# Causal attention steps: second pass over four banks, first pass head by head over three single banks

## The chip, the cores and the metric

One core of one Trainium2 chip runs the whole program. The time is that of the device in microseconds, from launch to end, and smaller is better. TensorE (PE in the profile) multiplies matrices into PSUM, an accumulator memory of eight banks of 512 fp32 numbers for each of 128 partitions. VectorE (DVE) and ScalarE (ACT) read the banks. GpSimd (POOL) masks, and the queue of SyncE (SP) starts the transfers. The engines run beside each other, each takes its own instructions in order, and they meet only at semaphores.

## The reference, cut to what matters

The reference is a stack of four attention layers, each followed by a mixture of experts, on an input of 4 batches x 1024 positions x 128 features (16 heads of 8). Attention 1 and attention 4 are causal, and they are the ones that the change touches:

```python
scores = jnp.einsum('bhqd,bhkd->bhqk', q, k) / sqrt(d)
causal = jnp.tril(jnp.ones((T, T), dtype=bool))
scores = jnp.where(causal[None, None], scores, -jnp.inf)
attn = jax.nn.softmax(scores, axis=-1)
out = jnp.einsum('bhqk,bhkd->bhqd', attn, v)
```

Attention 4 turns q and k by their positions first (rope) and is otherwise the same. Attention 2 (decay) and attention 3 (sparse) use the same function `attend` with tables, and the edits leave their code as it was.

## The kernel before, in words

`attend` goes through 16 steps, one for each batch and each group of four heads (G x B = 4 x 4). A step makes the softmax of its four heads in two passes, and the passes of neighbouring steps are laid over each other: while step n does its second pass, the first pass of step n+1 runs in the gaps.

**First pass** (`first_scores` on PE, L857 to L876; `maxima` on DVE, L1022 to L1030). It finds the maximum of every query row. A tile is a block of 128 queries of one head against up to 512 keys. For one head there are 12 tiles: blocks i = 0 to 3 have one of width 128, 256, 384, 512; blocks i = 4 to 7 have one of 512 and then one of 128, 256, 384, 512. The eight tiles that touch the diagonal ("edge" tiles, in the code `edge`) need their last 128 columns masked; that is a second matmul of an identity with a triangle (`ident_b`, `tri`, L874), added into the same bank. A score matmul uses 64 of the array's 128 rows (heads 0 and 1 lie in rows 0 to 63, heads 2 and 3 in rows 64 to 127), the mask matmul uses all 128. Before, two heads that lie in different halves go together (`who = range(2)`): two score matmuls into two neighbouring banks, on an edge tile two masks, and one DVE reduction over both banks. So a step has 24 pairs, `M_BANKS = (0, 2)` gives two places for a pair (banks 0 and 1, banks 2 and 3), and PE may fill one place while DVE reads the other (L860).

**Second pass** (`second_scores`, L896 to L915; exp on ACT, L1005; mask on POOL, L1096; `values`, L882 to L894). It goes through 12 units, blocks of 128 keys against up to 512 queries, of widths 512, 384, 256, 128, 512, 512, 384, 256, 128, 512, 512, 512. Each unit has four score matmuls (in two pairs of heads, `PER = 2`), four exps, and eight short matmul instructions that sum the values into bank 7. Scores have three banks (4, 5, 6), so a pair may be written when only one exp of the pair before it is still to come (L950).

**The order on PE** is written out in `body` (L932 to L974). For each slot (a unit and one of its two pairs): wait for the exps, two second-pass scores, and then the first-pass tiles that a small planner puts in this slot by width (`slot_end`, L677 to L683). `values` of unit u-1 come behind the second slot of unit u. First-pass tiles lie in the first 20 slots (units 0 to 9); `PRE` of them come ahead of the first slot. Behind them the four slots of units 10 and 11 follow, with DVE's `negate` (L1043), PE's `turn_maxima` (L880), ACT's `copy_row` (L983) and a small store that hands the maxima to the next step, and then `values` of units 10 and 11. The first pass of step 0 stands alone ahead of the 16 steps, and step 15 has no first pass beside it.

Of the kernel before, what the change touches and what calls it, by code (L numbers as in the profile page):

```python
# [77 lines left out]
def hybrid_program(nc, t, out):  # L78
    ctx = ExitStack()
    with ctx:  # L80
# [543 lines left out]
        def attend(cfg):  # L624
# [13 lines left out]
            def pair_of(h):  # L638
                return h % 2
# [23 lines left out]

            who = range(2) if causal else HEADS
            parts = [(h, i, m, min(CH, (T if full else P * (i + 1)) - CH * m))
# [5 lines left out]
            wide = [(CH - q0) * (3 if far[u] else 1) for u, (I, j, q0) in enumerate(units[:UM]) for k in range(PER)]  # L671
            PRE = 9 if adds else 2 if causal else 3

# [20 lines left out]
            with ExitStack() as mem:  # L694
# [35 lines left out]

                S_BANKS, M_BANKS, O_BANK = ((4, 5, 6), (0, 2), 7) if causal else ((0, 1, 2, 3), (4, 5, 6), 7)
                NM, NS = len(M_BANKS), len(S_BANKS)
# [123 lines left out]
                def _(pe):  # L856
                    def first_scores(b, it, some):  # L857
                        for n in some:
                            h, i, m, width = parts[n]
                            pe.wait_ge(*m_taken(it * NP + max(0, n - NM + 1)))  # L860
                            base = M_BANKS[n % NM]
                            if not causal:
                                nc.tensor.matmul(bank[base][:, 0:width], QA[b][rows_of(h), pair_of(h), i * P:(i + 1) * P],  # L863
                                                 KA[b][rows_of(h), pair_of(h), m * CH:m * CH + width], start=True,
                                                 stop=True).then_inc(m_scores.sem, 1)
                                continue
                            edge = P * (i + 1) <= CH * (m + 1)
                            for s in range(2):
                                rows = slice(HALF * s, HALF * s + HALF)
                                ins = nc.tensor.matmul(bank[base + s][:, 0:width], QA[b][rows, h, i * P:(i + 1) * P],  # L870
                                                       KA[b][rows, h, m * CH:m * CH + width], start=True, stop=True)
                            if edge:
                                for s in range(2):
                                    ins = nc.tensor.matmul(bank[base + s][:, width - P:width], ident_b[:], tri[:],  # L874
                                                           start=False, stop=True, skip_group_check=True)
                            ins.then_inc(m_scores.sem, 1)  # L876
# [55 lines left out]
                    def body(g, b, last):  # L932
# [14 lines left out]
                        for k, (u, x) in enumerate(slots):  # L947
                            if causal:

                                pe.wait_ge(*exped(max(0, score_number(it, u, 2 * x) - 1)))  # L950
                                second_scores(g, b, it, u, 2 * x)
                                second_scores(g, b, it, u, 2 * x + 1)
                            else:
                                pe.wait_ge(*exped(max(0, score_number(it, u, x) - NS + 1)))
                                second_scores(g, b, it, u, x)
# [59 lines left out]
                def _(v):  # L1015
# [6 lines left out]
                    def maxima(g, it, some):  # L1022
                        for n in some:
                            h, i, m, width = parts[n]
                            base = M_BANKS[n % NM]
                            if causal:
                                v.wait_ge(*m_scores(it * NP + n + 1))
                                nc.vector.tensor_reduce(mx[:, h::2, i, m], psum[:, base:base + 2, 0:width], AX.X,  # L1028
                                                        ALU.max).then_inc(m_taken.sem, 1)
                                continue  # L1030
# [598 lines left out]
```

## Time and profile before

| what | us |
|---|---|
| time, median of 3 runs | 4566.33 |
| lowest and highest of them | 4555.86, 4569.5 |
| time of the profiled execution | 4555.16 |
| its span, first to last instruction | 4553.1 |
| PE busy | 3294.2 (72%) |
| DVE busy | 3129.2 (69%) |
| ACT busy | 2077.0 (46%) |
| POOL busy | 300.4 (7%) |

The profiled execution lies 11.2 us (0.25%) below the median of the runs, and 2.06 us of its time lie outside its span. The two causal attentions fill about 170 to 716 us and 3755 to 4306 us of the span. A row of the timeline gives the start, the length from the first start to the last end of a run of like instructions, the engine, the line, and their number. A matmul's length holds its pipeline, so the time that PE gives to it is read from the start of it to the start of the next one. PEclk is the granted clock of TensorE as a share of full speed; it has two levels, 1.0 (2.4 GHz) and 0.5 (1.2 GHz), and a value between is a mean over a stretch.

### The profile page before, as it was taken

What the parts mean: (1) busy time and instruction counts of PE and PEld (TensorE: products, weight loads), DVE (VectorE), ACT (ScalarE), POOL (GpSimd) and SP (SyncE); (2) the same over time, 40 slices, a digit from 0 to 9 for tenths busy, and PEclk for the clock granted to TensorE, in tenths of its full rate; (3) what the DMA queues carried; (4) which work ended last, traced back from release to release, by engine and by line L of the source; (5) the groups of instructions that cost most, each with busy time, mean ns of one, the idle gap of its engine ahead of it and who ended that gap; (6) DMA issues with size and microseconds to landing.
All of it is one profiled execution on the core that took longest, in us unless ns stands there. A gap on an engine that the chain in (4) does not pass through costs nothing. (4 is left out here: it accounts for less than half of the span.)

```text
span 4553.1 us, 64114 instructions
## 1 busy us (share of the span) xinstructions
PE 3294.2 (72%) x19421; PEld 1205.1 (26%) x19533; DVE 3129.2 (69%) x7977; ACT 2077.0 (46%) x4223; POOL 300.4 (7%) x361
## 2 busy tenths in 40 slices
PE   2588885932688788878859468888867756888677
PEld 1222223621111111111136212222215521222155
DVE  5567763555788888888746578888875556776454
ACT  2277672323255454545533335445442214767522
POOL 1011111014000000000000000000000011111100
PEclk9699995966699999999979778888887977999879
DMA  2211102935221211211020220111110021111100
GB/s 53 71 35 35 40 14 58 250 107 133 72 63 28 82 42 49 65 49 34 17 54 0 59 83 21 58 42 39 33 41 18 21 55 49 36 40 31 45 14 18
DMA packets 129005, 233.69 MB, mean 51 GB/s; under 512 B 31086, under 2 KB 81838, under 8 KB 125390
## 3 DMA queue, kind: packets, MB, share of 16 engines
q1 hardware_dynamic: 128736, 230.39, 19.2%
q8 instruction: 134, 2.20, 0.2%
q14 instruction: 135, 1.11, 0.1%
HBM read 168.76 MB, written 82.99 MB: 55 GB/s over the span
## 5 line engine op out<-in xcount | busy, mean ns | idle before, releaser
L1005 ACT ACTIVATE Ex<-bank 128x512 f32<-128x512 f32 (+3 forms) x3328 | 1575.4, 524 | 1140.3 <-PE bank L921 528.4
L1034 DVE CUSTOM_DVE_ANT_0 waste<-bank,tab_m 128x512 bf16<-128x512 f32 (+3 forms) x1792 | 1051.1, 627 | 155.4 <-PE bank L863 114.7
L1028 DVE TENSOR_REDUCE mx<-bank 128x2 f32<-128x1024 f32 (+3 forms) x768 | 707.8, 956 | 305.5 <-PE bank L874 237.8
L863 PE MATMUL bank<-KA,QA 64*128 64x512 bf16 (+3 forms) x1792 | 641.7, 398 | 221.9 <-DVE mx L1034 134.5
L891 PE MATMUL bank<-Ex,Vt 128*9 128x512 f32 (+3 forms) x6656 | 783.1, 544 | 18.4 <-ACT Ex L1005 17.6
L1069 DVE TENSOR_TENSOR bank<-bank,tab_e 128x512 f32<-128x512 f32 (+1 forms) x1088 | 648.4, 624 | 195.3 <-PE bank L906 176.0
L906 PE MATMUL bank<-QA,KA 64*128 64x512 bf16 (+3 forms) x2816 | 629.1, 357 | 157.1 <-ACT Ex L1005 132.4
L1480 DVE SCALAR_TENSOR_TENSOR x_sb<-bank,weight,x_sb 128x128 f32 x1088 | 307.6, 345 | 274.1 <-PE bank L1396 272.3
L906 PEld LDWEIGHTS bank<-QA,KA 64*128 64x128 bf16 x2816 | 168.2, 94 | 710.7 <-ACT Ex L1005 641.0
L870 PE MATMUL bank<-KA,QA 64*128 64x512 bf16 (+3 forms) x1536 | 261.4, 345 | 123.4 <-DVE mx L1028 68.8
L1396 PEld LDWEIGHTS bank<-w_down,h 128*128 128x128 f32 x2176 | 284.9, 194 | 185.7 <-issue 114.2
L356 PE MATMUL bank<-ident,xn 128*128 128x128 f32 x288 | 75.3, 413 | 357.1 <-DVE xn L344 352.1
L1396 PE MATMUL bank<-w_down,h 128*128 128x128 f32 x2176 | 297.3, 281 | 49.3 <-DVE h L1473 33.4
L863 PEld LDWEIGHTS bank<-KA,QA 64*128 64x128 bf16 x1792 | 157.6, 95 | 599.7 <-DVE mx L1034 445.4
L1414 PE MATMUL bank<-xT,w_up 128*128 x512 | 274.1, 630 | 38.8 <-PEq L1221 29.5
L921 PE MATMUL bank<-lows,pick 64*128 64x512 bf16 x512 | 206.0, 403 | 124.0 <-DVE bank L1069 98.2
L1096 POOL TENSOR_SCALAR_AFFINE_SELECT Ex<-Ex 128x512 f32<-128x512 f32 x256 | 163.1, 637 | 1000.3 <-ACT Ex L1005 1000.3
L906 PE MATMUL bank<-QF,KF 128*128 128x512 bf16 x448 | 185.0, 413 | 10.5 <-ACT Ex L1005 5.5
L1194 POOL TENSOR_TENSOR x_sb<-x_sb,b_o 128x1024 f32<-128x1024 f32 x12 | 29.6, 2502 | 2128.5 <-DMA b_o<-in_bo 2128.5
L891 PEld LDWEIGHTS bank<-Ex,Vt 128*9 128x9 f32 x6656 | 100.3, 89 | 240.4 <-ACT Ex L1005 112.1
L356 PEld LDWEIGHTS bank<-ident,xn 128*128 128x128 f32 x288 | 54.1, 226 | 371.6 <-issue 249.0
L1449 ACT ACTIVATE h<-bank,b_up 128x512 f32<-128x512 f32 x128 | 87.2, 687 | 142.8 <-PE bank L1414 142.7
(155 smaller groups left out, 2445.2 us busy)
## 6 DMA issues: line engine op xcount, KB each, us to landing
q_d<-split SPq DMA_DIRECT2D x128, 96.0 KB, 1.8
k_d<-split SPq DMA_DIRECT2D x128, 96.0 KB, 1.9
QA<-q_d SPq DMA_DIRECT2D x128, 96.0 KB
KA<-k_d SPq DMA_DIRECT2D x128, 96.0 KB
Vt<-V_sb SPq DMA_DIRECT2D x64, 144.0 KB
ol_d<-Ov SPq DMA_DIRECT2D x512, 18.0 KB
QA<-q_d SPq DMA_DIRECT2D x128, 64.0 KB
KA<-k_d SPq DMA_DIRECT2D x128, 64.0 KB
```

The costliest lines, as they stand in the source:

```text
L863: nc.tensor.matmul(bank[base][:, 0:width], QA[b][rows_of(h), pair_of(h), i * P:(i + 1) * P], KA[b][rows_of(h), pair_of(h), m * CH:m * CH + ...
L870: ins = nc.tensor.matmul(bank[base + s][:, 0:width], QA[b][rows, h, i * P:(i + 1) * P], KA[b][rows, h, m * CH:m * CH + width], start=True, ...
L891: ins = nc.tensor.matmul(bank[O_BANK][32 * h:32 * h + VW, q0:CH], Vt[b][:, j, h * VW:(h + 1) * VW], Ex[:, u % 2, h, 0:CH - q0], start=firs ...
L906: ins = nc.tensor.matmul(dst, K[:, j * P:(j + 1) * P], Q[:, I * CH + q0:(I + 1) * CH], start=True, stop=not by_pe)
L921: nc.tensor.matmul(score_bank(it, u, x), pick[rows_of(h), :], lows[it % 2][rows_of(h), pair_of(h), I * CH:(I + 1) * CH], start=False, stop ...
L1005: nc.scalar.activation(Ex[:, u % 2, h, 0:CH - q0], score_bank(it, u, x)[:, 0:CH - q0], ACT.Exp).then_inc(exped.sem, 1)
L1028: nc.vector.tensor_reduce(mx[:, h::2, i, m], psum[:, base:base + 2, 0:width], AX.X, ALU.max).then_inc(m_taken.sem, 1)
L1034: nc.vector.tensor_tensor_reduce(out=waste[:, n % 2, 0:width], in0=bank[base][:, 0:width], in1=tab_m[g % 2][:, h, c0:c0 + width], scale=1. ...
L1069: nc.vector.tensor_tensor(s, s, tab_e[:, h, c0:c0 + CH - q0], ALU.mult if full else ALU.add).then_inc(biased.sem, 1)
L1396: ins = nc.tensor.matmul(bank[Y_BANKS[d % 2]][:, k * P:(k + 1) * P], h[:, d % 2, k * P:(k + 1) * P], w_down[:, e, :], start=True, stop=True)
L1414: nc.tensor.matmul(bank[H_BANKS[e % 2]][:], w_up[:, e, :], moving, start=True, stop=True).then_inc(up.sem, 1)
L1480: nc.vector.scalar_tensor_tensor(out=x_c[k], in0=bank[Y_BANKS[d % 2]][:, k * P:(k + 1) * P].unsqueeze(1), scalar=weight[:, bass.ds(c * TPC ...
```

## The change

For the causal attentions alone:

- The second pass gets four banks (0 to 3) where it had three, and PE waits for the exps with one more still open: `score_number(it, u, 2 * x + 1) - NS + 1`, so that all exps but the last two must be over, where it was all but the last one.
- The first pass gets three single banks (4, 5, 6) where it had two places of two banks. It goes head by head, in the order 0, 2, 1, 3, with 48 tiles in a step where it had 24 pairs.
- On an edge tile the mask comes directly behind the tile's own score matmul, where it was two score matmuls and then two masks.
- DVE makes 48 reductions of up to 512 columns where it made 24 of up to 2 x 512.
- `PRE` is 3 tiles where it was 2 pairs. The planner spreads the other 45 tiles by the same rule over the same 20 slots.

```diff
-            who = range(2) if causal else HEADS
+            who = HEADS
-            PRE = 9 if adds else 2 if causal else 3
+            PRE = 9 if adds else 3
-                S_BANKS, M_BANKS, O_BANK = ((4, 5, 6), (0, 2), 7) if causal else ((0, 1, 2, 3), (4, 5, 6), 7)
+                S_BANKS, M_BANKS, O_BANK = (0, 1, 2, 3), (4, 5, 6), 7
...
-                            edge = P * (i + 1) <= CH * (m + 1)
-                            for s in range(2):
-                                rows = slice(HALF * s, HALF * s + HALF)
-                                ins = nc.tensor.matmul(bank[base + s][:, 0:width], QA[b][rows, h, i * P:(i + 1) * P],
-                                                       KA[b][rows, h, m * CH:m * CH + width], start=True, stop=True)
+                            edge = causal and P * (i + 1) <= CH * (m + 1)
+                            ins = nc.tensor.matmul(bank[base][:, 0:width], QA[b][rows_of(h), pair_of(h), i * P:(i + 1) * P],
+                                                   KA[b][rows_of(h), pair_of(h), m * CH:m * CH + width], start=True, stop=True)
                             if edge:
-                                for s in range(2):
-                                    ins = nc.tensor.matmul(bank[base + s][:, width - P:width], ident_b[:], tri[:],
-                                                           start=False, stop=True, skip_group_check=True)
+                                ins = nc.tensor.matmul(bank[base][:, width - P:width], ident_b[:], tri[:],
+                                                       start=False, stop=True, skip_group_check=True)
                             ins.then_inc(m_scores.sem, 1)
...
-                                pe.wait_ge(*exped(max(0, score_number(it, u, 2 * x) - 1)))
+                                pe.wait_ge(*exped(max(0, score_number(it, u, 2 * x + 1) - NS + 1)))
...
-                                nc.vector.tensor_reduce(mx[:, h::2, i, m], psum[:, base:base + 2, 0:width], AX.X,
+                                nc.vector.tensor_reduce(mx[:, h, i, m:m + 1], bank[base][:, 0:width], AX.X,
                                                         ALU.max).then_inc(m_taken.sem, 1)
```

The wait ahead of each tile is unchanged in form (L860): tile n waits until tile n - NM has been read, and NM is now 3 single tiles where it was 2 pairs.

## Rows read from the trace of the kernel before

**Rows 1.** The page: busy time of the engines over the whole span.
```profile
PE 3294.2 (72%) x19421; PEld 1205.1 (26%) x19533; DVE 3129.2 (69%) x7977; ACT 2077.0 (46%) x4223; POOL 300.4 (7%) x361
```

**Rows 2.** Windows: lone first pass, 15 overlapped steps, last step, of the first causal attention.
```profile
core 0: us, PE busy (x) PEld busy (x) DVE busy (x) ACT busy (x) POOL busy (x), PEclk, DMA share, GB/s
170.00:202.30 32.30, 16.84 (x80) 4.65 (x80) 21.88 (x25) 0.00 (x0) 0.00 (x0) 0.50 0.36 108
202.30:674.30 472.00, 384.78 (x3355) 105.46 (x3355) 335.57 (x375) 330.65 (x761) 76.46 (x120) 0.98 0.12 30
674.30:716.00 41.70, 29.69 (x169) 4.66 (x165) 0.00 (x0) 24.96 (x57) 5.10 (x8) 0.62 0.03 6
```

**Rows 3.** One line, L1043 (DVE's `negate`), in the second causal attention: first and last.
```profile
L1043 DVE TENSOR_REDUCE nmax<-mx x16: 219/220/221, 3794.4 to 4265.7; 128x32 f32<-128x64 f32 x16
```

**Rows 4.** Groups by form of the reductions, 202.3 to 674.3: busy, mean ns, idle before.
```profile
L1028 DVE TENSOR_REDUCE mx<-bank 128x2 f32<-128x1024 f32 x180 | 216.6, 1223 | 46.5 <-PE bank L870 30.4 <-PE bank L874 13.7
...
L1028 DVE TENSOR_REDUCE mx<-bank 128x2 f32<-128x256 f32 x60 | 24.8, 424 | 74.3 <-PE bank L874 74.1
```

**Rows 5.** Timeline of DVE in one step: two reductions back to back, and the step's boundary.
```profile
339.74 2.36 DVE L1028 TENSOR_REDUCE mx<-bank 128x2 f32<-128x1024 f32 x2 [0.40 <-PE bank L874]
...
364.74 0.43 DVE L1028 TENSOR_REDUCE mx<-bank 128x2 f32<-128x256 f32 x1 [4.95 <-PE bank L874]
```

**Rows 6.** Timeline of PE in the same step: start, length, line, count, idle before.
```profile
333.04 0.23 PE L870 MATMUL bank<-KA,QA 64*128 64x128 bf16 x2
333.21 0.29 PE L874 MATMUL bank<-tri,ident_b 128*128 128x128 bf16 x2
333.42 0.23 PE L870 MATMUL bank<-KA,QA 64*128 64x128 bf16 x2
...
337.31 0.34 PE L906 MATMUL bank<-QA,KA 64*128 64x384 bf16 x2 [0.58 <-ACT Ex L1005]
337.48 0.38 PE L870 MATMUL bank<-KA,QA 64*128 64x512 bf16 x2
337.79 0.28 PE L874 MATMUL bank<-tri,ident_b 128*128 128x128 bf16 x2
338.01 1.04 PE L891 MATMUL bank<-Ex,Vt 128*9 128x512 f32 x8
338.99 0.28 PE L906 MATMUL bank<-QA,KA 64*128 64x256 bf16 x2
...
357.49 0.28 PE L874 MATMUL bank<-tri,ident_b 128*128 128x128 bf16 x2
357.71 0.41 PE L891 MATMUL bank<-Ex,Vt 128*9 128x128 f32 x8
358.05 0.39 PE L906 MATMUL bank<-QA,KA 64*128 64x512 bf16 x2
359.12 0.39 PE L906 MATMUL bank<-QA,KA 64*128 64x512 bf16 x2 [0.69 <-ACT Ex L1005]
359.44 1.05 PE L891 MATMUL bank<-Ex,Vt 128*9 128x512 f32 x8
...
364.25 0.23 PE L870 MATMUL bank<-KA,QA 64*128 64x128 bf16 x2
```

**Rows 7.** Who waited for whom, 333.05 to 357.65: us in total, times, longest.
```profile
PEld bank L906 <- ACT Ex L1005: 9.2, 15, 1.0
...
PEld bank L870 <- DVE mx L1028: 3.5, 6, 1.2
```

**Rows 8.** Timeline of ACT in the same step: the four exps of unit 11.
```profile
361.06 2.16 ACT L1005 ACTIVATE Ex<-bank 128x512 f32<-128x512 f32 x4
```

**Rows 9.** Timeline of PE in the lone first pass: an edge pair of 512.
```profile
182.64 0.61 PE L870 MATMUL bank<-KA,QA 64*128 64x512 bf16 x2 [0.29 <-DVE mx L1028]
183.18 0.40 PE L874 MATMUL bank<-tri,ident_b 128*128 128x128 bf16 x2
183.51 0.61 PE L870 MATMUL bank<-KA,QA 64*128 64x512 bf16 x2
```

More of the change, by code:

```diff
@@ L861, in first_scores @@
                             base = M_BANKS[n % NM]
[L862 to L866, printed above, removed]
-                            edge = P * (i + 1) <= CH * (m + 1)
-                            for s in range(2):
-                                rows = slice(HALF * s, HALF * s + HALF)
-                                ins = nc.tensor.matmul(bank[base + s][:, 0:width], QA[b][rows, h, i * P:(i + 1) * P],
-                                                       KA[b][rows, h, m * CH:m * CH + width], start=True, stop=True)
+                            edge = causal and P * (i + 1) <= CH * (m + 1)
+                            ins = nc.tensor.matmul(bank[base][:, 0:width], QA[b][rows_of(h), pair_of(h), i * P:(i + 1) * P],
+                                                   KA[b][rows_of(h), pair_of(h), m * CH:m * CH + width], start=True, stop=True)
                             if edge:
-                                for s in range(2):
-                                    ins = nc.tensor.matmul(bank[base + s][:, width - P:width], ident_b[:], tri[:],
-                                                           start=False, stop=True, skip_group_check=True)
+                                ins = nc.tensor.matmul(bank[base][:, width - P:width], ident_b[:], tri[:],
+                                                       start=False, stop=True, skip_group_check=True)
                             ins.then_inc(m_scores.sem, 1)
```

## Prediction

> **What bounds the kernel now.** The page comes first [rows 1]: no engine is busy over the whole span, so shares of the whole say little, and the two causal attentions have to be read alone. The windows by stage [rows 2] cut the first of them into a lone first pass (32 us, clock 0.50), 15 steps with both passes, and a last step with the second pass alone. The 15 steps take 472.0 us, 31.5 each, at a granted clock of 0.98, nearly all at the upper level of 2.4 GHz. The second causal attention has the same length: its `negate` runs from 3794.4 to 4265.7 [rows 3], 471.3 us for 15 steps. So 30 steps of 31.5 us carry nearly all that the change can move. Per step DVE is busy 335.57/15 = 22.4 us, ACT 22.0 and PE 25.7 [rows 2]: nobody is full, and the step is set by engines that hand work to each other in order.
>
> I then read one step that the clock left alone, from its first tile at 333.04 to the first tile of the next at 364.25 [rows 6]: 31.2 us. It has two parts. The working part goes from the first tile to the last mask at 357.49, 24.45 us; all first-pass tiles lie in it. The boundary goes from there to 364.25, 6.76 us: two units of exps and values and the hand-over of the maxima, in which DVE stands idle for 4.95 us [rows 5]. In the working part PE waits for ACT and for DVE (its score loads 9.2 us, its first-pass loads 3.5 us, waits of loads that may run beside a matmul) [rows 7].
>
> **PE's own work in the working part, before.** I take the time from the start of one instruction group to the start of the next, where no wait stands between [rows 6]:
> - A pair of second-pass scores, 384 wide: 337.48 - 337.31 = 0.17. It goes with the width: 0.23 for 512, 0.12 for 256, 0.07 for 128. The 20 pairs cost 8 x 0.23 + 4 x (0.17 + 0.12 + 0.07) = 3.3 us. Two heads in different halves of the array cost as much as one.
> - Values: 0.98 for 512 (338.01 to 338.99), 0.34 for 128 (357.71 to 358.05), by interpolation 0.77 and 0.55. Units 0 to 7 lie inside: 3 x 0.98 + 2 x 0.77 + 2 x 0.55 + 0.34 = 5.9, and 0.5 more for the switch described next, 6.4 us.
> - A switch between half-array and full-array matmuls. From a pair of 512 to its mask it is 0.31 (337.48 to 337.79), where 512 columns at 2.4 GHz are 0.21; from 128 wide it is 0.17 (333.04 to 333.21), where the columns are 0.05; from scores to values 0.32 (359.12 to 359.44). So each switch costs about 0.1 us beyond the columns.
> - From the first of two masks to what follows is 0.21 to 0.22 (333.21 to 333.42, 337.79 to 338.01, 357.49 to 357.71), of which the second mask takes about 0.06 (two in 0.29, where one is 0.23 as for any 128-wide one). A lone mask thus costs 0.15, a switch again included.
> - An edge pair costs 0.17 + 0.21 = 0.38 at 128 and 0.31 + 0.22 = 0.53 at 512, on average 0.455; 16 of them 7.3 us. A plain pair is 0.22, 8 of them 1.8 us.
>
> Together 3.3 + 6.4 + 7.3 + 1.8 = 18.8 us, less 0.2 behind the last mask's start: 18.6 of 24.45. PE loses 5.9 us to waits here.
>
> **Head by head with the mask behind each tile (the large term).** Each edge tile now makes both switches alone, where a pair shared them. One tile costs 0.17 + 0.15 = 0.32 at 128 and 0.31 + 0.15 = 0.46 at 512, on average 0.39; 32 of them are 12.4 us where there were 7.3: +5.1 us. The 16 plain tiles cost 1.8 us if two still find free banks together, and 16 x 0.22 = 3.5 if none do: 0 to +1.7. PE's work becomes 23.7 to 25.4 us, and only 5.9 us of waiting were there to cover it. What the row shows is the 0.31 from score to mask, and the sum goes by it. The Trainium skill ("TensorE: Matmul & The Clock Gate", "Step-by-step: what each phase is for") says that weights are loaded ahead of a running matmul when the row groups don't conflict or a background buffer takes them, so that the next load hides. By that the switch would be free and the change would come out faster; the rows of this trace show the load standing open (0.31 against 0.21). It is rival 1.
>
> **DVE's reductions.** Durations are 1223 ns for 1024 columns and 424 for 256 [rows 4]: 1.04 ns a column and 0.16 fixed. Two of 1024 back to back take 2.36 [rows 5], so the second costs 1.14, and about 0.08 of the fixed part is hidden. 18,432 columns a step give 19.2 us, with 24 x 0.08 in all 21.1 before and with 48 x 0.08 23.0 after: +1.9 us; where a reduction stands alone its fixed cost is 0.16, so the other end is +3.8. I take 1.9, since the walk below has DVE mostly in a queue. DVE needs at least 0.5 (first tile) + 23.0 - 1.8 (the last three tiles) = 21.7 us before the last tile can be written. That is under PE's 23.7, so PE is the bound and DVE follows closely.
>
> **Four score banks, three single banks.** The waits of scores for exps go, save few: a pair now needs only the exps of the pair before the last. ACT needs 2.16 us for a unit of 512 [rows 8], and between two slots PE now has more than that half of work. A tile may be written when the third before it has been read, which leaves DVE up to two tiles (1.2 us at 512, 0.4 at 128), about the cover of one pair before. Values of 0.98 us still go past that cover. Bounds: none of the 5.9 us left, or all.
>
> **Walk through one step.** I set the starts down, slot by slot, with the planner's new order (3 tiles ahead, then 5, 3, 2, 2, 1, 2, 0, 1, 5, 3, 4, 3, 2, 2, 2, 1, 1, 0, 3, 3), the costs above, 0.25 from a mask to its reduction, 0.42 from a score to its exp, and 0.06 from a read bank to PE. Slot 0 starts at 0.94 us, unit 1 at 4.4, unit 4 at 10.5, unit 5 at 13.6, unit 6 at 18.0, unit 7 at 20.8, unit 9 at 24.0, the last mask at 26.9. Waits for exps are gone except at the masked 256-wide units (0.2 each, POOL's mask). PE waits for DVE in units 4, 5 and 9, about 2 us in all. DVE ends at 28.6 with `negate`, behind it `turn_maxima` at 28.9 is not held up, and ACT's eight exps of units 10 and 11 lead the boundary as they do now: 6.5 us for 6.76. The step is 33.4 us against 31.2: **+2.2 us, times 30 is +66 us.**
>
> **The ends.** The lone first pass runs at the lower level (0.50) [rows 2]. There a pair edge tile of 512 took 0.54 + 0.33 = 0.87 [rows 9]. Single it is 0.54 + 0.25 = 0.79, and 0.11 less for each 128 columns less: 8 x (0.79 + 0.68 + 0.58 + 0.47) = 20.2, with 16 x 0.43 plain 27.1 us of PE, for about 24 us now (DVE busy 21.88 of it): +3.5 each, +7. The last step has no first pass; its ACT is busy 24.96 of 41.7 us at clock 0.62 [rows 2], values at the low clock lead it, and the extra bank gives 0 to 2 us: -1 each, -2. Transfers, POOL and the other stages keep their work, at nothing: no queue is reordered, and DMA is busy 0.12 of these steps [rows 2].
>
> **Sum.** 4555.2 (profiled) + 66 + 7 - 2 = 4626 us. The profiled execution was 11.2 us below the median of the runs; a median after may lie that much higher, which the range holds.
>
> **Rivals.**
> 1. *Faster: the switch is hidden for single tiles.* A single score leaves half the array idle, so the mask's weights might load beside it. An edge tile then costs its columns and 0.07, on average 0.20; PE needs 3.3 + 6.4 + 6.4 + 3.5 = 19.6 and DVE's 21.7 decides, with 1 us of waits and 6.5 of boundary 29.2 a step: -2.0 x 30 = -60, 4495 us. It decides once a switch costs under 0.03 us. Against it: the three switches measured all cost 0.1, from either side. Chance 0.08. With the switch as measured but no wait at all the step is 23.7 + 6.5 = 30.2, about 4532: 0.03.
> 2. *No change: the waits give way.* PE's new work falls just into the 5.9 us and leaves a step of 31 to 31.6. For it: four score banks take most waits for ACT away. Against it: 5.1 of 5.9 are spent by the edge tiles alone, and DVE's load rises too. 4545 to 4568, chance 0.09.
> 3. *Much slower: the waits stay whole.* In-order coupling keeps its 5.9 us on top of 24.4: 30.3 + 6.5 = 36.8, +5.6 x 30 + 7, 4730 us; 0.10 for over 4685.
> 4. *The forecast,* a step of 31.7 to 35.3, 4569 to 4685: 0.70.
>
> **Chances.** About 0.3% (14 us) is what a measurement of this kernel can tell from no change. Faster 0.11, same 0.09, slower 0.80. The range 4563 to 4685 leaves out the faster cases, most of the even one, and the waits kept whole.
>
> **What would show it.** In the profile after: `negate` to `negate` 33.4 us (right between 32.3 and 34.5); about 0.31 from a 512-wide score of one head to its mask and 0.46 to the next tile; PE's busy time up by about 5 us a step; PE's waits for exps down to a small part of 9.2 us; the reductions at 0.29, 0.42, 0.56 and 0.69 us, 1536 of them. It is wrong if the mask starts 0.21 behind a 512-wide score (rival 1), or if PE's waits for DVE grow above 5 us a step (rival 3).

## The result, and the profile after

| | us |
|---|---|
| before, median of 4 runs beside it | 4561.09 (4554.74 to 4569.5) |
| after, median of 4 runs | 4667.86 (4656.83 to 4671.36) |
| ratio, with its 95% interval | 1.0229 (1.0201 to 1.0256) |
| span of the profiled execution, before and after | 4553.1, 4654.7 |

The change makes the kernel 2.3% slower, 101.6 us between the two profiled spans. The forecast was slower by 1.6%, 4626 us in a range of 4563 to 4685. The direction held, and the time lies inside the range, 42 us above the forecast. Of these, 11 us are the distance between the profiled execution, from which the sum started, and the median; from profiled to profiled execution the change costs 101.7 us where the forecast had 71. The page of the kernel after answers to [rows 1]:

```profile
PE 3505.1 (75%) x19421; PEld 1294.3 (28%) x19533; DVE 3200.9 (69%) x8745; ACT 2044.4 (44%) x4223; POOL 300.5 (6%) x361
```

PE has the same 19421 matmuls and is busy 211 us longer (in part because matmuls take longer at the lower clock, see below); DVE has 768 instructions more. The windows by stage (lone first pass, 15 overlapped steps, last step of the first causal attention, and the 15 steps of the second) answer to [rows 2, 3]:

```profile
core 0: us, PE busy (x) PEld busy (x) DVE busy (x) ACT busy (x) POOL busy (x), PEclk, DMA share, GB/s
180.80:209.40 28.60, 26.68 (x80) 8.04 (x80) 24.79 (x48) 0.00 (x0) 0.00 (x0) 0.50 0.29 91
209.40:738.20 528.80, 488.95 (x3355) 145.98 (x3355) 368.86 (x737) 315.57 (x759) 76.14 (x120) 0.92 0.10 27
738.20:768.00 29.80, 19.81 (x173) 4.06 (x165) 0.17 (x1) 24.22 (x60) 5.08 (x8) 1.00 0.03 6
3852.80:4371.90 519.10, 478.80 (x3351) 145.46 (x3355) 367.29 (x736) 315.31 (x759) 76.13 (x120) 0.94 0.11 27
```

From the first to the last `negate`, the 15 steps went from 471.4 to 528.7 us in the first attention (472.0 and 528.8 in the windows, which are cut a little wider) and from 471.3 to 519.1 in the second, +105 us. The lone first pass went from 24.0 to 28.4 us in each, +9. The last steps, from `negate` to the start of the last copy of an output, went from 40.2 and 33.3 to 29.3 and 30.2, -14. Together +100 of the 101.6. And the granted clock of the 15 steps fell from 0.98 to 0.92 and 0.94. A timeline of `negate` (L1035 now) shows what a step costs where the clock did not fall, and a window of each kind shows the rest (columns as above):

```profile
457.84 0.22 DVE L1035 TENSOR_REDUCE nmax<-mx 128x32 f32<-128x64 f32 x1
...
491.03 0.22 DVE L1035 TENSOR_REDUCE nmax<-mx 128x32 f32<-128x64 f32 x1
```

```profile
354.10:390.00 35.90, 33.23 (x229) 9.79 (x225) 24.71 (x50) 21.20 (x53) 5.08 (x8) 0.90 0.12 32
423.20:457.80 34.60, 31.93 (x229) 9.68 (x225) 24.33 (x49) 21.12 (x52) 5.08 (x8) 0.95 0.12 32
457.80:491.00 33.20, 30.53 (x229) 9.64 (x225) 24.27 (x50) 21.20 (x53) 5.08 (x8) 1.00 0.13 35
```

An undisturbed step takes 33.19 us (491.03 - 457.84), against 31.20 before. In the first attention only 5 of the 15 steps were like that; nine others took 34.7 to 38.6 us (the two shown at clocks of 0.90 and 0.95), and the first step started at the lower level. Before, 11 and 12 of the 15 steps were undisturbed, and no other took over 32.6 us.

### The profile page after: what moved, and what is told of

Same layout as the page of the kernel before. It is cut to its first block and busy times, and to the rows that moved or that the text cites. A ratio compares the mean times of both kernels' runs of the same rounds, so it can differ in the third digit from the quotient of the medians.

```text
span 4654.7 us, 64882 instructions
## 1 busy us (share of the span) xinstructions
PE 3505.1 (75%) x19421; PEld 1294.3 (28%) x19533; DVE 3200.9 (69%) x8745; ACT 2044.4 (44%) x4223; POOL 300.5 (6%) x361
## 5 line engine op out<-in xcount | busy, mean ns | idle before, releaser
L997 ACT ACTIVATE Ex<-bank 128x512 f32<-128x512 f32 (+3 forms) x3328 | 1551.3, 527 | 1266.2 <-PE bank L913 525.7
L863 PE MATMUL bank<-KA,QA 64*128 64x512 bf16 (+3 forms) x3328 | 1111.9, 379 | 319.1 <-DVE mx L1026 134.9
L1020 DVE TENSOR_REDUCE mx<-bank 128x1 f32<-128x512 f32 (+3 forms) x1536 | 779.1, 553 | 349.9 <-PE bank L866 265.5
L898 PE MATMUL bank<-QA,KA 64*128 64x512 bf16 (+3 forms) x2816 | 619.1, 357 | 55.9 <-ACT Ex L997 42.5
L863 PEld LDWEIGHTS bank<-KA,QA 64*128 64x128 bf16 x3328 | 290.4, 95 | 835.4 <-DVE mx L1026 442.5
L1388 PE MATMUL bank<-w_down,h 128*128 128x128 f32 x2176 | 297.3, 281 | 49.1 <-DVE h L1465 33.4
L866 PE MATMUL bank<-tri,ident_b 128*128 128x128 bf16 x1024 | 246.3, 241 | 0.0
L866 PEld LDWEIGHTS bank<-tri,ident_b 128*128 128x128 bf16 x1024 | 99.7, 97 | 236.6 <-issue 198.4
```

What stands on the lines that cost most here:

```text
L863: ins = nc.tensor.matmul(bank[base][:, 0:width], QA[b][rows_of(h), pair_of(h), i * P:(i + 1) * P], KA[b][rows_of(h), pair_of(h), m * CH:m ...
L866: ins = nc.tensor.matmul(bank[base][:, width - P:width], ident_b[:], tri[:], start=False, stop=True, skip_group_check=True)
L898: ins = nc.tensor.matmul(dst, K[:, j * P:(j + 1) * P], Q[:, I * CH + q0:(I + 1) * CH], start=True, stop=not by_pe)
L997: nc.scalar.activation(Ex[:, u % 2, h, 0:CH - q0], score_bank(it, u, x)[:, 0:CH - q0], ACT.Exp).then_inc(exped.sem, 1)
L1020: nc.vector.tensor_reduce(mx[:, h, i, m:m + 1], bank[base][:, 0:width], AX.X, ALU.max).then_inc(m_taken.sem, 1)
L1388: ins = nc.tensor.matmul(bank[Y_BANKS[d % 2]][:, k * P:(k + 1) * P], h[:, d % 2, k * P:(k + 1) * P], w_down[:, e, :], start=True, stop=True)
```

## Where the forecast's steps stand in the new trace

The switch. PE's timeline in a step (the starts of score, mask, score, mask) answers to [rows 6]:

```profile
427.79 0.23 PE L863 MATMUL bank<-KA,QA 64*128 64x128 bf16 x1
427.95 0.23 PE L866 MATMUL bank<-tri,ident_b 128*128 128x128 bf16 x1
428.11 0.23 PE L863 MATMUL bank<-KA,QA 64*128 64x128 bf16 x1
...
433.54 0.38 PE L863 MATMUL bank<-KA,QA 64*128 64x512 bf16 x1
433.85 0.23 PE L866 MATMUL bank<-tri,ident_b 128*128 128x128 bf16 x1
434.01 0.39 PE L863 MATMUL bank<-KA,QA 64*128 64x512 bf16 x1
```

A 512-wide score of one head is followed by its mask 0.31 us later, and the next tile comes 0.16 behind that: 0.47 for the tile, forecast 0.46. At 128 wide it is 0.16 + 0.16. A lone score leaves half the array idle, and still the mask's weights don't load beside it. The weight loads (PEld) of the same stretch show it:

```profile
433.38 0.10 PEld L863 LDWEIGHTS bank<-KA,QA 64*128 64x128 bf16 x1
433.85 0.10 PEld L866 LDWEIGHTS bank<-tri,ident_b 128*128 128x128 bf16 x1 [0.37 <-issue]
434.01 0.09 PEld L863 LDWEIGHTS bank<-KA,QA 64*128 64x128 bf16 x1
```

The load for the tile at 433.54 follows on another half-array matmul and starts 0.16 us ahead of its own matmul. The load of the mask starts only with the mask, at 433.85, and that of the next tile only with the tile, at 434.01. So the first rival (a hidden switch) fell at once. The Trainium skill says in "TensorEngine Tiling (Array Packing)", "Tiling Modes", that a change of tiling mode drains the engine; by that rule, the trace agrees. The forecast had weighed another rule of the Trainium skill, of "TensorE: Matmul & The Clock Gate", "Step-by-step: what each phase is for" (weights loaded ahead); for a change between half and full array the measured 0.31 decides against it.

The reductions by form, 200 to 700 us, answer to [rows 4]:

```profile
L1020 DVE TENSOR_REDUCE mx<-bank 128x1 f32<-128x512 f32 x345 | 220.7, 685 | 55.6 <-PE bank L863 30.8 <-PE bank L866 23.4
...
L1020 DVE TENSOR_REDUCE mx<-bank 128x1 f32<-128x128 f32 x112 | 31.2, 289 | 71.4 <-PE bank L866 68.7
```

They take 0.69 and 0.29 us, as worked out. The working part of a step (first tile to last mask) is 33.19 less the boundary, which is 456.39 to 462.45 below: 27.1 us against 26.9 walked, and the boundary 6.1 against 6.5. PE waits there twice for ACT, 0.43 and 0.67 us:

```profile
456.39 0.23 PE L866 MATMUL bank<-tri,ident_b 128*128 128x128 bf16 x1
...
459.43 0.39 PE L898 MATMUL bank<-QA,KA 64*128 64x512 bf16 x2 [0.43 <-ACT Ex L997]
...
461.47 1.04 PE L883 MATMUL bank<-Ex,Vt 128*9 128x512 f32 x8 [0.67 <-ACT Ex L997]
462.45 0.23 PE L863 MATMUL bank<-KA,QA 64*128 64x128 bf16 x1
```

The clock. The fall itself can be seen in the same timeline of PE in another step, 8 us behind `negate` (354.12), in the stretch of 256- and 384-wide tiles with masks that follows on the boundary:

```profile
361.95 0.32 PE L863 MATMUL bank<-KA,QA 64*128 64x384 bf16 x1
362.21 0.29 PE L866 MATMUL bank<-tri,ident_b 128*128 128x128 bf16 x1
362.43 0.50 PE L863 MATMUL bank<-KA,QA 64*128 64x384 bf16 x1
362.86 0.29 PE L866 MATMUL bank<-tri,ident_b 128*128 128x128 bf16 x1
```

The same 384-wide tile takes 0.26 us to its mask, and the next one 0.43. PE had not been waiting just before. In the step whose starts at 427.79 are shown above, the same matmuls followed on the boundary with the same distances, and the clock did not fall there (a 384-wide tile to its mask 0.25 to 0.27 us). So this stretch goes with the fall, but does not bring it about each time.

## The experiments

Two theories stood at the start: **switch** (PE pays 0.1 us for each change between half-array and full-array matmuls, and that fills the step) and **reductions** (24 more DVE instructions do). "Undisturbed step" is the distance of two `negate` between which the clock stayed at its upper level. The table has all runs; ratios are to the kernel before, beside it on the same chip, and where two kernels ran on different chips their ratios compare better than their medians. PEclk is that of the 15 steps of the first causal attention.

| kernel | undisturbed step, us | PEclk | median, us | ratio, 95% interval |
|---|---|---|---|---|
| before | 31.20 | 0.98 | 4561.09 | |
| after | 33.19 | 0.92 | 4667.86 | 1.0229 (1.0201 to 1.0256) |
| masks_behind | 35.46 | 0.74 | 4920.27 | 1.0803 (1.0734 to 1.0872) |
| two_reductions | 31.65 | 0.97 | 4571.95 | 1.0051 (1.0034 to 1.0068) |
| three_score_banks | 34.62 | 0.77 | 4822.05 | 1.059 (1.0569 to 1.061) |
| masks_grouped | 33.85 | 0.93 | 4656.68 | 1.0224 (1.0201 to 1.0246) |
| four_single_banks | 33.65 | 0.92 | 4690.35 | 1.0281 (1.0248 to 1.0313) |
| grouped_four | 31.50 | 0.98 | 4568.55 | 1.0021 (1.0001 to 1.004) |
| no_masks | none | 0.91 | 4552.6 | 0.9986 (0.9972 to 1.0) |
| clock_fill | 33.20 | 0.91 | 4663.55 | 1.0225 (1.0201 to 1.0249) |
| fill_narrow | 34.05 | 0.99 | 4628.59 | 1.0164 (1.0135 to 1.0193) |
| wide_first_after | 33.65 | 0.96 | 4631.84 | 1.0163 (1.0138 to 1.0187) |
| wide_first_before | 34.00 (second attention) | 0.88 | 4719.18 | 1.0355 (1.0327 to 1.0384) |
| fill_last | 31.20 | 0.97 | 4556.16 | 0.9996 (0.9984 to 1.0008) |

**1. The masks' place alone** (`masks_behind`), on the kernel before:

```diff
                             for s in range(2):
...
-                            if edge:
-                                for s in range(2):
-                                    ins = nc.tensor.matmul(bank[base + s][:, width - P:width], ident_b[:], tri[:],
-                                                           start=False, stop=True, skip_group_check=True)
+                                if edge:
+                                    ins = nc.tensor.matmul(bank[base + s][:, width - P:width], ident_b[:], tri[:],
+                                                           start=False, stop=True, skip_group_check=True)
```

> The kernel before with one edit: inside a pair each edge tile's mask comes directly behind its own scores (scores, mask, scores, mask), everything else as before (pairs, pair reductions, three score banks). Theory 'switch' (each change between half-array and full-array matmuls costs TensorE 0.1 us): PE's work in a step rises by 32 x 0.39 - 16 x 0.455 = 5.1 us against 5.9 us of waits, and an undisturbed step goes from 31.2 to 32.5 to 34 us; the whole kernel 40 to 80 us slower, more where the granted clock falls more often. Rival 'reductions' (the 24 more instructions on VectorE cost the time): a step stays at 31.2 to 31.5 and the time within 10 us of before.

The undisturbed step and the 15 steps of the first attention (timeline of `negate`, and a window with its columns as above):

```profile
293.72 0.22 DVE L1042 TENSOR_REDUCE nmax<-mx 128x32 f32<-128x64 f32 x1
329.18 0.22 DVE L1042 TENSOR_REDUCE nmax<-mx 128x32 f32<-128x64 f32 x1
```

```profile
209.10:849.50 640.40, 575.64 (x3347) 150.00 (x3347) 341.19 (x375) 329.88 (x759) 76.11 (x120) 0.74 0.09 22
```

This is the only undisturbed step of the run, and the clock was at its upper level from its start to its end. Moving 32 masks a step costs 4.3 us of step (35.46 for 31.20), and PE is busy 30.41 us in it where it was busy 25.39 in the step of [rows 6], 5.0 us more for 5.1 worked out. The order on PE is the cause here, not DVE, though the step is longer than my 34. But the order does two things, and no run takes them apart: it adds 32 switches a step (3.2 us at 0.1 each), and it puts the second head's score behind the first's, where the two ran beside each other before (by the prediction's 0.17 for a pair of 384, as much as one; 320 columns on average, 16 times 0.13, is 2.1 us, an estimate). So the switch theory explains about three fifths of the added work.

The total is 371 us by the medians and not 40 to 80. The two profiled spans differ by 384 us (4937.1 for 4553.1). Thirty steps at 35.46 would be 128 us of that, and the lone passes and last steps add some 23; the rest, about 230 us, came with the clock, which settled into a pattern of 44.4 us a step. Here the order of four matmuls costs more through the clock than through the work that it adds.

**2. The reductions alone** (`two_reductions`), on the kernel before:

```diff
-                                nc.vector.tensor_reduce(mx[:, h::2, i, m], psum[:, base:base + 2, 0:width], AX.X,
-                                                        ALU.max).then_inc(m_taken.sem, 1)
+                                for s in range(2):
+                                    ins = nc.vector.tensor_reduce(mx[:, h + 2 * s, i, m:m + 1], bank[base + s][:, 0:width],
+                                                                  AX.X, ALU.max)
+                                ins.then_inc(m_taken.sem, 1)
```

> The kernel before with one edit: VectorE reads each pair with two reductions of one bank, where it was one over two banks; TensorE's order and both bank sets as before, a pair is released when its second reduction is over. Theory 'switch': VectorE's work rises by 24 x 0.08 = 1.9 us a step, part of it behind waits, an undisturbed step is 31.2 to 32.2 us and the time 0 to 30 us above before. Rival 'reductions': the step is 33 us or more, as in the changed kernel, and the time 55 us or more above before.

```profile
206.10:685.00 478.90, 386.21 (x3351) 105.42 (x3355) 356.33 (x735) 329.83 (x760) 76.44 (x120) 0.97 0.11 30
```

31.65 us: 0.45 of the step, and the clock stays. The reductions theory falls as the main cause; they carry 0.5% of the time.

**3. The fourth score bank taken back** (`three_score_banks`), on the kernel after:

```diff
-                S_BANKS, M_BANKS, O_BANK = (0, 1, 2, 3), (4, 5, 6), 7
+                S_BANKS, M_BANKS, O_BANK = (0, 1, 2) if causal else (0, 1, 2, 3), (4, 5, 6), 7
...
-                                pe.wait_ge(*exped(max(0, score_number(it, u, 2 * x + 1) - NS + 1)))
+                                pe.wait_ge(*exped(max(0, score_number(it, u, 2 * x) - 1)))
```

> The changed kernel with the second pass back on three banks (0, 1, 2) and its old wait (only one exp may still be open), bank 3 unused. What the fourth score bank is worth: the theory says that it took away the waits for ScalarE, 1 to 2 us a step, so an undisturbed step goes from 33.2 to 34 to 35.5 us and the kernel is 30 to 60 us slower than the changed one. Rival: TensorE is busy enough now that the bank hides nothing, step 33.2 to 33.5.

34.62 for 33.19: the fourth bank is worth 1.4 us a step, within 1 to 2 as expected. So the change holds a gain beside its losses. Without it the clock falls to 0.77 and the kernel is 154 us above the changed one by the medians, far beyond my 30 to 60; 30 times 1.43 us are 43 of it, and the clock is most of the rest.

**4. Pairs and grouped masks on the new banks** (`masks_grouped`): the planner and order of the kernel before, the banks of the kernel after, each tile released for itself:

```diff
+                            two = [bank[M_BANKS[(2 * n + s) % NM]] for s in range(2)]
+                            for s in range(2):
+                                pe.wait_ge(*m_taken(it * 2 * NP + max(0, 2 * n + s - NM + 1)))
...
+                            if edge:
+                                for s in range(2):
+                                    nc.tensor.matmul(two[s][:, width - P:width], ident_b[:], tri[:],
+                                                     start=False, stop=True, skip_group_check=True).then_inc(m_scores.sem, 1)
```

> The changed kernel's banks (four for the second pass, three single ones for the first) and its single reductions, but TensorE goes in pairs as before: scores of two heads, then their two masks, each tile released for itself; 2 pairs ahead of the first slot. Theory 'switch': PE's work in a step is back at 18.6 us, VectorE's 23.0 us decide, and with three banks for a pair it runs dry a little; an undisturbed step is 30.3 to 31.8 us, the time from 30 us under before to 25 us over it. Rival 'reductions': the step stays above 32.8 us, near the changed kernel's 33.2.

A miss: 33.85 us, though PE had its old order and work again (18.6 us by the prediction's count). What I had left small ("runs dry a little") is the cause to look for: a pair needs two of three banks, so DVE has one tile left while PE writes two. DVE's timeline has a wait ahead of nearly every pair, for instance

```profile
430.89 1.29 DVE L1033 TENSOR_REDUCE mx<-bank 128x1 f32<-128x512 f32 x2 [0.46 <-PE bank L879]
433.62 2.48 DVE L1033 TENSOR_REDUCE mx<-bank 128x1 f32<-128x512 f32 x4 [1.44 <-PE bank L879]
436.86 1.68 DVE L1033 TENSOR_REDUCE mx<-bank 128x1 f32<-128x512 f32 x4 [0.75 <-PE bank L873]
```

Two runs with one bank moved from scores to tiles tell this apart from the order.

**5. The same with four tile banks and three score banks** (`grouped_four`): `S_BANKS, M_BANKS, O_BANK = ((4, 5, 6), (0, 1, 2, 3), 7)` for the causal case, and the old wait.

> Pairs as before (two scores, two masks), single reductions that release each bank for itself, four single banks for tiles and three for scores. The run with grouped masks on three single banks had undisturbed steps of 33.85 us, far above my 30.3 to 31.8. If that came from a pair that finds only three banks (VectorE runs dry while TensorE waits for two of them), this one is at 31.2 to 31.7 us, as the run with two reductions (31.65). Rival: if the order of the slots or the release one by one costs, it stays above 32.5 us.

31.50 us and clock 0.98, though a score bank was given away for it: the pair with three banks was what held `masks_grouped`. Single reductions with single release cost 0.3 us a step over the kernel before, whose banks and order are the same.

**6. Single tiles with four tile banks and three score banks** (`four_single_banks`): the same line on the kernel after.

> The changed kernel's first pass (head by head, mask behind each tile) with four single banks 0 to 3, and the second pass back on three banks 4, 5, 6 with its old wait: one bank moved from scores to tiles. The run with three score banks and three tile banks had steps of 34.62 us where the clock stayed at its upper level, the changed kernel 33.19. Theory 'switch': TensorE's work decides, VectorE's cover is enough with three tiles, so a fourth tile bank brings under 0.5 us: undisturbed steps of 34.1 to 34.7 us. Rival 'tile banks' (three single banks are what holds the step): 33.5 us or less.

33.65 us, between the two expectations (two executions only). With `three_score_banks` (34.62) it says that a fourth tile bank is worth 1.0 us a step to single tiles, twice what I had allowed, and the fourth score bank 1.4. Against `grouped_four` (31.50, the same banks, reductions and releases) it shows what head by head with the mask behind costs, together with the planner's slots for single tiles: 2.15 us a step, where PE's work differs by 5.1 to 6.8. With four single banks such an order costs half of the 4.3 us of `masks_behind`.

These runs make a chain from the kernel before to the kernel after, each link by the undisturbed step: 31.20, single reductions and releases 31.50 (+0.30), head by head with the mask behind 33.65 (+2.15), and one bank moved from tiles to scores 33.19 (-0.46, which is 1.43 won and 0.97 lost).

**7. No masks in the first pass** (`no_masks`), `edge = False` on the kernel after; this leaves out the mask of the maxima.

> The changed kernel without the mask matmuls of the first pass (that part of the computation is left out: the maxima also see keys behind the diagonal). 32 masks a step go, with both their switches. PE's work in the working part falls from about 24 us by 32 x (0.15 + 0.10) = 8 us to 16, VectorE's 23.0 us decide: undisturbed steps of 30 to 31 us. Theory 'the clock falls where half-filled single matmuls and masks alternate': no fall of the granted clock inside the 15 steps, or as few as before (3 in 15). Rival: falls as often as in the changed kernel, 9 in 15.

The kernel is back at the time of before, 115 us under the changed one. But the clock did not hold: 0.91 and 0.90, with a short fall in every step behind the first, and steps of 31.2 to 32.3 us with them. That is 88 and 95 us at the lower level, where the kernel after has 88 and 63. So the alternation with masks is not needed for a fall; this theory of the clock fell as put. The falls cost little here. With 8 us less of PE work a step PE may no longer be what ends the step, but no run shows that.

**8. The wait at the boundary filled** (`clock_fill`), on the kernel after:

```diff
+                        for k in range(3 if causal and not last else 0):
+                            nc.tensor.matmul(bank[6][:, 0:CH], ident_b[:], QA[b][:, 0, 0:CH], start=True, stop=True)
                         values(b, it, U - 1)
```

> The changed kernel with three idle matmuls (full array, 512 columns, 0.21 us each) into the free bank 6 ahead of the last values of each step, where TensorE waits 0.67 us for ScalarE. They lie in that wait, so undisturbed steps stay at 33.2 to 33.3 us. Theory 'the fall of the clock 8 us behind negate follows on TensorE's waits at the boundary': those falls go, leaving those at 21 us, low clock in the 15 steps down from 62 to 88 us to under 30, kernel 20 to 40 us faster than the changed one. Rival (the falls follow on the narrow tiles and masks behind the boundary): the same falls, time within 10 us of the changed kernel.

The filler lay in the wait (step 33.20) and changed nothing: clock 0.91, falls at 7.8 to 8.2 us behind `negate` as before it. PE's long wait at the boundary is not what the fall follows on; the wait of 0.43 us ahead of it was not filled.

**9. The narrow stretch filled** (`fill_narrow`), on the kernel after, behind the tiles of slot 0:

```diff
+                            for j in range(4 if causal and not last and k == 0 else 0):
+                                nc.tensor.matmul(bank[3][:, 0:CH], ident_b[:], QA[b][:, 0, 0:CH], start=True, stop=True)
```

> The changed kernel with four idle full-array matmuls of 512 columns (0.21 us each) into score bank 3, which is free there, behind the tiles of slot 0, about 3 us behind the first tile of a step: just ahead of where the granted clock fell in 9 of its 15 steps, in a stretch of 128- and 256-wide single tiles with masks. Filling the wait at the boundary instead had left those falls in place. Theory 'the fall follows on this stretch': undisturbed steps rise by 0.85 us to 34.0, the falls at about 8 us behind negate go, low clock in the 15 steps under 40 us (88 and 63 in the changed kernel), kernel 0 to 30 us faster than the changed one. Rival (work of this kind does not hold the clock): the falls stay and the kernel is 25 us slower than the changed one.

```profile
207.70:721.20 513.50, 472.30 (x3399) 148.91 (x3415) 364.31 (x736) 315.25 (x759) 76.14 (x120) 0.99 0.10 28
```

The falls are gone but for two short ones in each attention (clock 0.99, 26 of the 30 steps at 34.05 to 34.1), and with 0.86 us more in every step the 15 steps take 513.5 us for 528.8. The kernel is 39 us under the changed one by the medians, and 30 us by the ratios to the kernel before beside each (1.0164 and 1.0229), whose intervals do not meet; 0 to 30 was expected. The kernel has more work and takes less time, so the clock is a cost of its own in the change.

**10, 11. Wide tiles first** (`wide_first_after`, `wide_first_before`), query blocks in reverse order on either kernel:

```diff
-                     for i in range(TPB) for m in range(T // CH) if full or P * (i + 1) > CH * m for h in who]
+                     for i in (reversed(range(TPB)) if causal else range(TPB)) for m in range(T // CH) if full or P * (i + 1) > CH * m for h in who]
```

> The changed kernel with the first pass's query blocks in reverse order (blocks 7 to 0), so a step starts with 512-wide tiles and the narrow ones with masks of blocks 0 to 3 come last. The same work. Theory 'the fall follows on the stretch of narrow tiles at the start, where TensorE also comes out of the boundary': the falls at 8 us behind negate go or move to the end of the step; low clock in the 15 steps under 60 us, time 10 to 40 us under the changed kernel; undisturbed steps 33.0 to 34 us, as wide tiles cover better. Rival: as many falls elsewhere, time within 10 us.

> The kernel before with the same reversal of the query blocks. Its clock falls only 3 times in 15 steps, so little is to be had from the clock: undisturbed steps 30.8 to 31.8 us (VectorE has its long tiles while TensorE comes out of the boundary, the short ones at the end let negate come earlier), time within 20 us of before. If narrow tiles at the end make VectorE run dry, 32 us and more.

On the kernel after, it is 36 us faster by the medians (30 by the ratios): clock 0.96, falls at the very end of steps, most of them of 3.4 us, undisturbed 33.65. On the kernel before it is 3.5% slower, a clear miss of "within 20 us", for two reasons. The first row is an undisturbed step in the second attention: 34.00 us for 31.20, so the case of "32 us and more" came true, and 30 times 2.8 is 84 us. The other rows show the first attention. In most steps the clock falls for 10 us around `negate`, where narrow tiles and the boundary now meet, which makes them 37.5 us and accounts for the other 69 us of the 153 that the 30 steps grew by:

```profile
3905.50:3939.50 34.00, 25.84 (x227) 7.16 (x225) 22.20 (x25) 22.22 (x51) 5.08 (x8) 1.00 0.12 33
566.30:603.90 37.60, 29.65 (x231) 7.47 (x227) 22.25 (x26) 22.25 (x51) 5.08 (x8) 0.86 0.11 30
603.90:641.40 37.50, 29.54 (x227) 7.37 (x227) 22.16 (x26) 22.25 (x51) 5.08 (x8) 0.86 0.12 30
```

**12. An attempt to beat both** (`fill_last`): idle matmuls in the last step of the kernel before, where its clock is low.

```diff
+                            elif causal:
+                                for j in range(2 if x == 0 and units[u][2] == 0 else 1):
+                                    nc.tensor.matmul(bank[1][:, 0:CH], ident_b[:], QA[b][:, 0, 0:CH], start=True, stop=True)
```

> The kernel before, with idle full-array matmuls of 512 columns in step 15 of the causal attentions alone, one behind each slot and two behind the first slot of the 512-wide units, into bank 1, which has no tiles then. In the kernel before that step takes 40.2 and 33.3 us with the clock at its lower level for most of it, and 29.2 to 30.9 us in kernels whose last step ran at the upper level. If filling holds the clock there too, both last steps take 29 to 31 us and the kernel is 5 to 15 us faster than before (0.1 to 0.3%). Rival: the fillers cost TensorE time in the chain of scores and exps and the clock falls all the same, last steps of 34 us and more, time equal or above before.

```profile
677.30:711.00 33.70, 29.41 (x203) 6.65 (x195) 0.17 (x1) 25.65 (x58) 5.08 (x8) 1.00 0.03 5
```

The clock is held (1.00), and both last steps take 33.2 us, for 40.2 and 33.3. In `two_reductions`, whose last step has the same instructions as that of the kernel before, a last step with the clock at 1.00 takes 30.8 us; so the fillers cost 2.4 us a step themselves, as they stand in the chain of scores and exps. The ratio (0.9984 to 1.0008) shows no gain. None of the kernels that do the whole work beats the kernel before.

## Why the prediction was right or wrong

**PE's added work and the walk: right in size.** A single tile costs 0.47 at 512 and 0.32 at 128, the working part took 27.1 us for 26.9, the boundary 6.1 for 6.5, and the step 33.19 for 33.4. PE is busy 30.53 us in an undisturbed step for 25.39 before, 5.1 us more as forecast. Over 30 steps that is +60 us for +66. By the chain of runs, the net 1.99 us a step are +2.15 for the order on PE, +0.30 for single reductions and releases, and -0.46 for the bank moved from tiles to scores; the order alone, on the banks of before, costs 4.3. One reading was incomplete: "each edge tile now makes both switches alone" names the switches for the 5.1 us, and about 2 of them are heads that no longer run beside each other.

**Waits: partly right.** The waits for exps did not vanish. In the working part of the undisturbed step (462.45 to 489.60, answers to [rows 7]), the waits of PE's loads for ACT and DVE were

```profile
PEld bank L898 <- ACT Ex L997: 4.9, 8, 0.9
PEld bank L863 <- DVE mx L1020: 3.3, 11, 0.5
```

That is 4.9 us for 9.2, less but not "a small part", and 3.3 us for DVE where the walk had about 2. The step still came out close to the walk.

**The granted clock: the step that failed.** "The 15 steps take 472.0 us ... at a granted clock of 0.98, nearly all at the upper level", and the sum carried that on as given. After, it was 0.92 and 0.94. The 15 steps grew by 105.0 us where 30 x 1.99 = 59.7 come from the work; the other 45 us are the clock, a term that the sum put at nothing. Without them the span would be some 4609 us. That the time still lies inside the range is in part luck: the range was made for steps of 31.7 to 35.3 us by work and waits, and the steps came to 35.2 and 34.6 on average by the clock. I had asked what a busier PE does to the waits, and not what another mix of its matmuls does to its clock.

**The ends: the lone pass nearly, the last step by the clock again.** The lone first pass rose by 4.5 us each for 3.5 (the prediction's own rows, 27.1 against 24, give 3.1). The last step fell by 10.9 and 3.0 us where I took 1 each. [Rows 2] show the first of them at 0.62, and after it ran at 1.00. Its work alone fits the forecast: with the clock at 1.00 the last step of before takes 30.8 us (`two_reductions`) and that of after 29.3, which is -1.5. The rest is the clock, and not shown to be the change's: in `two_reductions` the same instructions took 30.8 us in one attention and 36.9 in the other, in `grouped_four` 30.8 and 39.3. The ends gave -5 where the sum has +5.

**Rivals.** Rival 1 is refuted by the starts shown above. (Its 4495 us leave out the +5 us of the ends, and its 30.2 us a step give 4530 rather than 4532.) The measured time lies outside those of rival 2 (no change) and rival 3 (all waits stay, over 4685 us), and the waits for DVE stayed under the 5 us that would have spoken for rival 3.

The sum by the measured terms: 4553.1 + 59.7 (work) + 45.3 (clock in the steps) + 8.9 (lone passes) - 13.9 (last steps) = 4653.1, for a span of 4654.7.

## What to carry to other kernels

Count a change between half-array and full-array matmuls as work of its own (0.1 us here, each way), and keep matmuls of one kind together, above all two that run beside each other in different halves of the array. When a resource is set free one by one, ask how many places a unit of work needs at once: a pair with three banks in place of four lost at least 2.35 us a step here (33.85 for 31.50, with a score bank more), single tiles 1.0. And where an edit changes the order of TensorE's matmuls, read the granted clock of every step, and price the edit at both levels before trusting a sum.

## What the runs showed of the hardware that was not expected

The granted clock can fall to its lower level in steps in which TensorE hardly waits. How busy the engine is does not put the kernels in order. In undisturbed steps, all at 1.00, PE is busy 25.39 of 31.21 us (81%) in the kernel before, 30.41 of 35.46 (86%) in `masks_behind` and 30.53 of 33.20 (92%) in the kernel after; the clocks of their 15 steps are 0.98, 0.74 and 0.92. (Over the 640.40 us of the 15 steps of `masks_behind`, PE is busy 90%, but there the low clock itself stretches the matmuls.)

Most falls of the kernel after (12 of the 17 that start inside a step) came 7.7 to 8.2 us behind `negate`, in the stretch of single half-array matmuls, short masks and switches behind the boundary. Four full-array matmuls of 512 columns in that stretch kept the clock (0.99); three of them in a wait some 5 us earlier did not (0.91). Reversing the order of the same tiles raised the clock in one kernel (0.92 to 0.96) and lowered it in the other (0.98 to 0.88). What exactly makes it fall is not settled: `no_masks` has no alternation with masks and still has short falls, in `masks_behind` most falls start at `negate` or 14 us behind it, and the same matmuls ran through in one step of the kernel after and met a fall in another.
